# Attention, routing and the first expert tiles reordered in a one-core transformer block with top-2 experts

### Which function is being tuned?

```python
x = L0_attn_x                                  # (2, 1024, 128) float32
mod = (_silu(L0_c) @ L0_wmod).reshape(2, 6, 1, -1)
sa, ca, ga, sb, cb, gb = (mod[:, i] for i in range(6))   # ga, gb: sign kept, size at least 0.25
h = _layernorm(x) * (1 + ca) + sa
# attention part: a linear recurrence along the sequence
h = h @ W_in.T + b_in
s = s * decay + B_p * h[t];  y[t] = C_p * s    # for t in sequence order
x = x + ga * (_layernorm(y @ W_out.T + b_out) * gamma + beta)
# experts: top 2 of 8 for every token
h = _layernorm(x) * (1 + cb) + sb
logits = (h @ gate_w + gate_b) / 0.9           # softmax over the two highest
expert_out = gelu(h @ w1[e] + b1[e]) @ w2[e] + b2[e]     # w1 (8, 128, 512), w2 (8, 512, 128)
x = x + gb * (_layernorm(sum_over_two(prob * expert_out)) * ln_g + ln_b)
```

### Which lines change?

The diff rewrites what comes before the expert tiles and interleaves their first twelve with the routing of the last two chunks:

- W_out takes the factors of the recurrence and is centred over its columns, and one product gives the mixed rows twice, with the gain and without it. Squares of the latter, summed by ScalarE, are the variance, and no mean is taken. The input bias is added by TensorE, and the scan reads the product from PSUM.
- The standard deviations of the first three norms are square roots on ScalarE and reciprocals on VectorE, in place of powers on GpSimd.
- The logits come from turned rows of the residual stream, with gate weights that hold the modulation, and are scaled by the reciprocal deviation afterwards.
- Chunk 0 is routed before chunk 1's residual; chunks 2 and 3 are ranked together, between early expert steps. The first two parts of the tile table are worked out on one partition, without a product on TensorE.
- The first-layer weights of tiles 0 to 11 are brought by DMA within SBUF; from tile 12 on VectorE copies them, three tiles ahead.

The core of the diff, with the orders of GpSimd, VectorE and TensorE (the second `for t in range(ALL_TILES)` of VectorE now starts at 12):

```diff
-AHEAD = 2
+AHEAD = 3
...
-GATE_TURN = 2
+GATE_TURN = 3
+TABLES_BY = 12
+TURN_AT = 9
+BY_DMA = 12
+LAST_CHUNK_AT = 3
...
+            def load_weights(t, w):
+                after(sp, s_gelu, 2 * (t - U + 1))
+                sp.dma_start(w1_now[:, t % U], w_flat[:, bass.ds(w + W1, F + FB)]).then_inc(s_w1_in[t % U], 16)
...
                             then(t - first)
+                    for t in early:
+                        load_weights(t, w[t - start])
...
             pool.wait_ge(s_rows, 16)
             affine_row(0, BETA, mix_b)
-            affine_row(0, GAMMA, mix_g)
-            pool.wait_ge(s_aff, 2)
-            first_residual(0)
-            inverse_root(NORM_MIX, 0)
-            first_residual(1)
-            nc.gpsimd.iota(send[:, :, :, P:P + 1].bitcast(U32), [[TOP, ALL_SLOTS], [1, TOP], [0, 1]], base=0,
-                           channel_multiplier=ALL_SLOTS * TOP)
-            nc.gpsimd.memset(send[:, :, :, P + 1:], 0.0).then_inc(s_const, 1)
-            inverse_root(NORM_X1, 0)
-            inverse_root(NORM_MIX, 1)
-            first_residual(2)
-            inverse_root(NORM_MIX, 2)
-            first_residual(3)
-            inverse_root(NORM_X1, 1)
-            inverse_root(NORM_MIX, 3)
-            dispatch(0, range(0, 2))
-            inverse_root(NORM_X1, 2)
-            dispatch(0, range(2, SLOTS))
-            dispatch(1, range(0, 2))
-            inverse_root(NORM_X1, 3)
-            dispatch(1, range(2, SLOTS))
+            pool.wait_ge(s_rowb, 1)
+            for c in range(CHUNKS):
+                first_residual(c)
+            dispatch(0)
+            dispatch(1)
             dispatch(2)
-            dispatch(3)
             for t in range(ALL_TILES):
+                if t == LAST_CHUNK_AT:
+                    dispatch(3)
...
+            def make_variance(c):
+                for t in range(SLOTS):
+                    if t % 2 == 0:
+                        act.wait_ge(s_o, 2 * c + t // 2 + 1)
+                    n = c * SLOTS + t
+                    ins = nc.scalar.activation(mixed[:, n], mixed_rows(t, 1), ACT.Square, scale=P ** -0.5,
+                                               accum_out=var_mix[:, n:n + 1])
+                ins.then_inc(s_var, 1)
+                deviation(NORM_MIX, c, var_mix[:, slots_of(c)], c + 1, s_var)
...
+            def inverse(i, c, centred=False):
+                s = slots_of(c)
+                dve.wait_ge(s_std[i], c + 1)
+                nc.vector.reciprocal(rstd[:, i, s], std[:, i, s]).then_inc(s_rstd[i], 1)
+                dve.wait_ge(s_rstd[i], c + 1)
+                if not centred:
+                    nc.vector.scalar_tensor_tensor(offset[:, i, s], moments[:, i, s, 0], -1.0, rstd[:, i, s],
+                                                   ALU.mult, ALU.mult).then_inc(s_offset[i], 1)
...
-                nc.vector.tensor_scalar(clamped[:, i], clamped[:, i], 0.25, None, ALU.max).then_inc(s_setup, 1)
-                dve.wait_ge(s_setup, before + 3)
+                k = set_up(ins)
+                dve.wait_ge(s_setup, k)
+                k = set_up(nc.vector.tensor_scalar(clamped[:, i], clamped[:, i], 0.25, None, ALU.max))
+                dve.wait_ge(s_setup, k)
                 nc.vector.scalar_tensor_tensor(gates[:, i], sign2[:, i], 1.0, clamped[:, i], ALU.subtract,
                                                ALU.mult).then_inc(s_gates, 1)
             def scan(c):
...
+            def make_x1(c):
+                inverse(NORM_MIX, c, centred=True)
+                dve.wait_ge(s_res1, c + 1)
                 for t in range(SLOTS):
                     n = c * SLOTS + t
-                    ins = nc.vector.scalar_tensor_tensor(scaled[:, t], ps_o[c % 2][:, t * D:(t + 1) * D],
-                                                         moments[:, NORM_MIX, n, 0:1], mix_g[:, batch_of(c)],
...
+                b = batch_of(c)
+                nc.vector.tensor_tensor(scaled_logits[:], ps_logit[:, 0:SLOTS * E].rearrange("p (t e) -> p t e", e=E),
+                                        rstd[:, NORM_X1, slots_of(c)].unsqueeze(2).to_broadcast([P, SLOTS, E]),
+                                        ALU.mult).then_inc(s_scaled, 1)
+                dve.wait_ge(s_scaled, c + 1)
+                nc.vector.tensor_tensor(logits[:, slots_of(c)], scaled_logits[:],
...
+                if t < BY_DMA:
+                    return
...
+            nc.vector.tensor_tensor(mix_g[:], gates[:, 0], row[:, GAMMA * D:(GAMMA + 1) * D].unsqueeze(1).to_broadcast(
+                [P, BATCHES, D]), ALU.mult).then_inc(s_aff, 1)
+            scan(0)
+            apply_gain(0)
+            x_stats(1)
+            dve.wait_ge(s_gate_p, 1)
+            nc.vector.tensor_copy(gate_c[:], ps_gate[:, 0]).then_inc(s_gate_c, 1)
+            nc.vector.tensor_tensor(logit_b[:], ps_gate[:, 1], row[:, GATE_B:GATE_B + E].unsqueeze(1).to_broadcast(
+                [P, BATCHES, E]), ALU.add).then_inc(s_gate_c, 1)
+            inverse(NORM_X, 1)
+            make_x1(0)
             x_stats(2)
-            x_stats(3)
-            make_gates(0)
-            scan(0)
-            mix_stats(0)
-            centre_mixed(0)
-            scan(1)
-            make_x1(0)
-            mix_stats(1)
-            centre_mixed(1)
-            scan(2)
-            scan(3)
-            mix_stats(2)
-            make_x1(1)
+            inverse(NORM_X1, 0)
             make_logits(0)
             pick(0)
             count_here(0)
-            mix_stats(3)
+            scan(1)
+            inverse(NORM_X, 2)
             rank(0)
-            make_x1(2)
+            x_stats(3)
+            note_pages(0)
+            apply_gain(1)
+            make_x1(1)
+            inverse(NORM_X, 3)
+            scan(2)
+            inverse(NORM_X1, 1)
             make_logits(1)
             pick(1)
             count_here(1)
-            note_holes(0)
             rank(1)
-            note_holes(1)
-            order_pages(0)
+            scan(3)
+            make_x1(2)
+            note_pages(1)
+            inverse(NORM_X1, 2)
             make_x1(3)
             make_logits(2)
-            pick(2)
-            count_here(2)
+            order_pages(0)
+            inverse(NORM_X1, 3)
             find_tiles(0)
-            rank(2)
-            make_table(0)
-            note_holes(2)
-            strike_out(0)
-            order_pages(1)
-            find_tiles(1)
+            make_logits(3)
             dve.wait_ge(s_w, 32)
             for t in range(AHEAD):
                 copy_weights(t)
-            make_logits(3)
-            pick(3)
-            make_table(1)
-            count_here(3)
-            rank(3)
+            pick(2, 2)
+            count_here(2, 2)
+            rank_pages(2, 2)
+            expert_step(0)
+            note_pages(2)
+            expert_step(1)
+            rank_rows(2, 2)
+            expert_step(2)
+            strike_out(0)
+            order_pages(1)
+            expert_step(3)
+            find_tiles(1)
+            expert_step(4)
+            note_pages(3)
             strike_out(1)
+            expert_step(5)
             order_late()
-            for t in range(ALL_TILES):
-                if t == U:
-                    find_tiles(2)
-                    make_table(2)
+            find_late_tiles()
+            expert_step(6)
+            expert_step(7)
+            expert_step(8)
+            expert_step(9)
+            expert_step(10)
+            make_late_table()
+            expert_step(11)
+            for t in range(TABLES_BY, ALL_TILES):
...
             def w_in_product(c):
-                after(pe, s_drive, c)
-                pe.wait_ge(s_hT, c + 1)
-                nc.tensor.matmul(ps_u[:], cols[:, WIN_COL:WIN_COL + P], hT[:, c], start=True, stop=True
-                                 ).then_inc(s_u, 1)
+                after(pe, s_state, c)
+                wide_ones = ones_r[:].unsqueeze(1).to_broadcast([P, SLOTS, P])
+                nc.tensor.matmul(ps_u[:], bin_hi[:], wide_ones, start=True, stop=False)
+                nc.tensor.matmul(ps_u[:], bin_lo[:], wide_ones, start=False, stop=False)
+                for h in range(HALVES):
+                    of = slice(h * HC, (h + 1) * HC)
+                    pe.wait_ge(s_hT, 2 * c + h + 1)
+                    ins = nc.tensor.matmul(ps_u[:, of], cols[:, WIN_COL:WIN_COL + P], hT[:, c, of], start=False,
+                                           stop=(h == HALVES - 1))
+                ins.then_inc(s_u, 1)
...
             def w_out_product(c):
-                if c >= 2:
-                    pe.wait_ge(s_scaled, c - 1)
-                    pe.wait_ge(s_mom[NORM_MIX], c - 1)
+                after(pe, s_x1, c * SLOTS)
+                b = batch_of(c)
+                pe.wait_ge(s_wmix, b + 1)
                 pe.wait_ge(s_state, c + 1)
-                nc.tensor.matmul(ps_o[c % 2][:], ones_r[:], bout_split[:].unsqueeze(1).to_broadcast([P, SLOTS, D]),
-                                 start=True, stop=False)
```

(143 more changed lines are left out.)

582 lines of the change are left out of this document (332 added, 250 removed).

### What did one profiled run look like?

How to read it: one execution, slowest core, us unless ns; L and a number is a source line. 1 busy time by engine, 2 the same in 40 slices (tenths; PEclk the granted TensorE clock), 3 DMA queues, 4 the chain that set the end, 5 groups by cost and what they waited for, 6 DMA issues and landing times.

```text
span 169.6 us, 3708 instructions
## 1 busy us (share of the span) xinstructions
PE 119.0 (70%) x831; PEld 108.5 (64%) x831; DVE 111.1 (66%) x521; ACT 92.3 (54%) x272; POOL 115.9 (68%) x183
## 2 busy tenths in 40 slices
PE   0456946886623644699999999999999999960000
PEld 0452642684522523499899999999999999960000
DVE  0488399799989897764643474356436457788970
ACT  3169634557235214246577677777777789950300
POOL 5449696495587777777777777579998644568440
PEclk9999987995555555557999999999999999996555
DMA  5899999100011111233233323222321774301610
GB/s 148 261 326 301 373 405 388 48 0 0 21 54 37 63 41 46 87 95 104 91 104 85 94 83 107 83 68 70 82 68 50 199 197 129 89 0 38 230 73 30
DMA packets 20946, 20.22 MB, mean 119 GB/s; under 512 B 2226, under 2 KB 17717, under 8 KB 20928
## 3 DMA queue, kind: packets, MB, share of 16 engines
q1 hardware_dynamic: 18656, 15.55, 30.5%
q0 software_dynamic: 2272, 4.46, 7.7%
HBM read 11.62 MB, written 8.84 MB: 121 GB/s over the span
## 4 chain that ended last, share of the span: by engine, by line
PE 47%; POOL 14%; DVE 12%; issue 7%; DMA 2%; ACT 2%; DVEq 0%; POOLq 0%; SPq 0%
PE ps_h L1284 20%; PE ps_y L1296 19%; POOL sorted_rows L540 9%; PE ps_t L1274 3%; PE ps_y L1184 2%; DVE xn L1042 2%; DVE stats L739 2%; DVE state L802 1%; POOL returned L548 1%; DMA sorted_rows<-send,place_u 1%; POOL rstd L497 1%; POOL rstd L509 1%; DMA tile_in<-sorted_rows 1%; PE ps_h L1197 1%; ACT drive L626 1%
## 5 line engine op out<-in xcount | busy, mean ns | idle before, releaser
L548 POOL DMA_INDIRECT returned<-y_tiles,back x39 | 39.0, 999 | 17.7 <-DVE y_tiles L1001 7.4
L700 ACT ACTIVATE hid<-ps_h,w_now 128x128 f32<-128x128 f32 x156 | 44.8, 368 | 6.9 <-PE ps_h L1284 5.5
L1284 PE MATMUL ps_h<-tile_T,w_now 128*128 128x128 f32 x312 | 42.9, 282 | 0.0
L1296 PE MATMUL ps_y<-w_all,hid 128*128 x312 | 41.8, 278 | 0.0
L540 POOL DMA_INDIRECT sorted_rows<-send,place_u x32 | 32.0, 1001 | 11.5 <-issue 9.4
L1284 PEld LDWEIGHTS ps_h<-tile_T,w_now 128*128 128x128 f32 x312 | 39.7, 199 | 0.0
L1296 PEld LDWEIGHTS ps_y<-w_all,hid 128*128 128x128 f32 x312 | 38.7, 196 | 0.0
L1001 DVE TENSOR_TENSOR y_tiles<-ps_y,w_all 128x128 f32<-128x128 f32 x39 | 11.3, 290 | 25.6 <-PE ps_y L1296 25.6
L1012 DVE COPY w_now<-w_all 128x516 f32 x39 | 19.0, 488 | 7.9 <-issue 7.7
L691 ACT ACTIVATE tile_T<-ps_t 128x128 f32<-128x128 f32 x39 | 10.9, 278 | 14.8 <-PE ps_t L1274 14.4
L497 POOL TENSOR_TENSOR rstd<-var_eps,neg_half 128x4 f32<-128x4 f32 x12 | 12.3, 1029 | 0.9
(11 more groups left out here) (159 smaller groups left out, 201.4 us busy)
## 6 DMA issues: line engine op xcount, KB each, us to landing
w_all<-in_weights SPq DMA_DIRECT2D x1, 4112.0 KB, 25.8
sorted_rows<-pad_row SPq DMA_DIRECT2D x1, 2808.0 KB, 15.9
tile_in<-sorted_rows SPq DMA_DIRECT2D x39, 72.0 KB
send<-returned SPq DMA_DIRECT2D x8, 256.0 KB, 4.0
x_sb<-in_x SPq DMA_DIRECT2D x4, 256.0 KB, 6.5
out<-xn SPq DMA_DIRECT2D x3, 256.0 KB, 2.8
returned<-y_tiles,back POOLq DMA_INDIRECT x39
w_all<-in_b SPq DMA_DIRECT2D x1, 512.0 KB, 16.3
```

The lines of the kernel that those rows point to most:

```text
L548: nc.gpsimd.indirect_dma_start(returned, bass.IndirectOffsetOnAxis(ap=back[:, t:t + 1], axis=0), y_tiles[:, t], None, bounds_check=PLACES ...
L700: ins = nc.scalar.activation(hid[:, k % 2, fb * P:(fb + 1) * P], ps_h[2 * (k % 2) + h][:, i * P:(i + 1) * P], ACT.Gelu, bias=w1_now[:, k % ...
L1284: ins = nc.tensor.matmul(ps_h[2 * (k % 2) + h][:, i * P:(i + 1) * P], w1_now[:, k % U, fb * P:(fb + 1) * P], tile_T[:, k % U], start=True, ...
L1296: ins = nc.tensor.matmul(ps_y[k % 2][:, 0:D], hid[:, k % 2, fb * P:(fb + 1) * P], w_flat[:, bass.ds(w + (W2 + fb * D), D)], start=(fb == 0 ...
```

### How long did it take before?

| What | Value |
|---|---|
| Median of 3 runs | 172.07 us (171.73 to 172.26) |
| Profiled execution: its own time | 171.3 us |
| Its span | 169.6 us |
| TensorE busy | 119.0 us (70%) |
| VectorE busy | 111.1 us (66%) |
| ScalarE busy | 92.3 us (54%) |
| GpSimd busy | 115.9 us (68%) |
| TensorE's mean granted clock | 0.822 |

### Did it help?

The edit cost 3.2% of the run time.

The changed kernel takes 179.26 us, the median of four runs (176.42 to 180.06), and the kernel before took 171.95 us beside it. The ratio is 1.032, with a 95% interval of 1.021 to 1.043. The ratios in this text leave out runs in a slower state that the medians hold, so this one is lower than that of the two medians, 1.043.

What follows compares the result with a forecast made beforehand. The prediction took the expert loop to be bound by TensorE, its start waiting for GpSimd. With 7 us gained, 3 lost to a stall and about one to bubbles, it put 172.1 at 168.5 us, range 162.5 to 175.

Steps and rivals of the forecast that it cites:

- A second term: Among the early expert tiles: about one us lost to bubbles.
- The order of the stages: Ahead of the expert loop: after sixteen dispatches end near 54, the tile table comes last, near 61, then tile 0.
- The front: Before the expert loop: chunk 0 placed at 32, chunk 1 at 44, first tile turned near 65, 7 us earlier.
- TensorE's clock: In the expert loop: some early tiles run at the low clock, as before, 1.71 us a layer against 0.91.
- Joint placement of chunks 2 and 3: Behind two expert steps: places near 73, dispatches end near 97 against 89, 25th return about 129, as before.
- The price behind tile 0: In the expert loop: 3 us lost to a stall near tile 32, about one to bubbles among early tiles.
- a stall near tile 32: Late in the expert loop: loads from tile 32 wait for the 25th return, so TensorE stalls some 3 us.
- The sum: Whole kernel: with 7 us gained, 3 lost to the stall and about one to bubbles, 172.1 becomes 168.5.
- The strongest way to slower: Early tiles: TensorE waits for VectorE and weights; nine low-clock tiles take 3.5 us each; about 178 us; slower 0.22.

### Why was the prediction wrong?

The prediction said 168.5 us, faster with a chance of 0.70, and its range ended at 175. The kernel became slower, 179.26 us. The main cause is that GpSimd's residual adds, moved into one row, hold up short operations of VectorE on the path to the first W_out product; the prediction put this at nothing. A second term, what is lost among the early expert tiles, was put at one us and was 7.1. The order of the stages came as forecast: the tile table was the last thing ahead of tile 0, and there was a stall at tile 32.

**The front.** It forecast chunk 0's places at 32 us, chunk 1's at 44, the tile table at 61, and tile 0 (the first expert tile) turned near 65, 7 us earlier than before. Measured were 37.3, 52.9, 67.4 and 70.9, 1.1 us earlier. This step failed, and it is the main cause of the outcome: GpSimd's four residual adds, which the change puts in one row right behind the first gates, run beside VectorE's four operations on the gain, which multiply W_out and its bias ahead of the first W_out product. The forecast had no term for that. Each of the first three takes about as long as one residual add, and the four take 4.32 us instead of 1.23. TensorE waits 2.20 us meanwhile; its granted clock from 12 to 20 us is 0.64, where it is 1.00 with the residuals moved behind the gain, and the first four W_out products take 2.10 us instead of 1.31. With that one move the kernel took 172.45 us instead of 179.26, and its ratio to the kernel before fell from 1.032 to 1.003, which is 5.0 us. Its front is near the forecast: chunk 0's places at 30.4, chunk 1's at 46.0, the table at 60.5, tile 0 turned at 63.9. In part that is luck, as two stretches were mis-sized against each other in both kernels: from chunk 0 to chunk 1 15.6 us pass where 12 were forecast, and from there to the table 14.5 where 17 were.

The trace before pointed the same way. VectorE's four residual steps of chunk 0 take 2.14 us with one of GpSimd's residual adds beside them, and those of chunk 1 take 1.11 us with none. From the timeline before:

```profile
23.25 2.14 DVE L828 SCALAR_TENSOR_TENSOR x_sb<-scaled,rstd,x_sb 128x128 f32<-128x128 f32 x4
23.28 1.43 POOL L520 TENSOR_TENSOR x_sb<-x_sb,mix_b 128x512 f32<-128x512 f32 x1
...
33.86 1.11 DVE L828 SCALAR_TENSOR_TENSOR x_sb<-scaled,rstd,x_sb 128x128 f32<-128x128 f32 x4
```

The page "SBUF — State Buffer" of the Trainium skill ("SBUF: two separate sides") says that VectorE and GpSimd share a pair of ports under an exclusive lock, held for a whole instruction, and that a VectorE operation in a two-port mode, or with two SBUF inputs while GpSimd reads SBUF, needs it. By that rule each gain operation waits for one residual add of 1.26 us (5.03 us for four), and the trace agrees: the first three start at 13.44, 14.69 and 16.08, and the fourth at 17.35, when the last add has ended. That the delay goes when the adds are moved is shown; that the lock is its mechanism rests on this agreement.

**TensorE's clock.** The prediction expected the low clock in some early tiles, as before, and gave the front none of it. With products of constants, which nobody reads, put into TensorE's longest waits, and the collision of the two engines left in, the changed kernel took 173.40 us (ratio 1.012), with a granted clock of 1.00 from 30 to 40 us instead of 0.60. With the residuals moved as well the products brought nothing more that can be told from the scatter (171.55 against 172.45 us). So collision and clock are not two separate prices: the collision makes one of the waits, and TensorE then does the work behind it mostly at the lower of its two levels, 1.2 GHz (granted clock 0.60 to 0.67 from 12 to 40 us).

**Joint placement of chunks 2 and 3.** It forecast their places near 73, the last row dispatch near 97, and the 25th return near 129. They came at 79.0, 103.4 and 135.9, later by 6 to 7 us, of which the front explains 6. In the kernel with later residuals, where tile 0 is turned near the forecast, the first dispatch for chunk 2 goes at 72.62, the last dispatch of all ends at 96.5, and the 25th return goes at 128.25. So GpSimd's part was forecast rightly. What the forecast did not see is how long TensorE would wait for chunk 2's rows at tile 9.

**The price behind tile 0.** It counted 3 us for a stall near tile 32 and about one for bubbles among the early tiles. The stall was 1.05 us (tile 32 follows tile 31 by 2.94 us instead of 1.89), and with later residuals there is none. The bubbles were 7.1 us by tile 11, counted against the kernel before: tile 9 waits 3.05 us for the rows of chunk 2, and TensorE comes out of that wait at 1.2 GHz, 1.71 us a layer instead of 0.89. This is the second mis-sized term. It is why later residuals alone only reach the kernel before: 8.1 us are gained at tile 0 and 7.7 spent behind it. With the residuals moved and chunk 2 placed ahead of the first expert step, tile 9 has no wait, and the median of four runs was 169.70 us. But tile 9 is turned at 87.43 against 87.56, as TensorE waits 2.51 us earlier on, for chunk 3. That this kernel beats the one before (171.28 us beside it) is not shown.

**The sum.** The terms do not add up to the figure: 172.1 less 7, plus 3, plus 1 is 169.1 us, not 168.5. Nor do they fit its own end of the expert loop, 147 to 148 us against 148.5 before, which would give about 171 us. This is small beside the two terms above.

**The strongest way to slower** named nine early tiles at the low clock, 3.5 us each, and about 178 us. The figure is near the measured one and the way is not, so the nearness is luck: from tile 3 to tile 8 the turns follow one another by 1.9 to 2.1 us.

What stays open is the share of the low clock alone once the collision is gone: the added products then also delayed the work behind them (chunk 0 was placed 2.2 us later), and no run had them fitted to the shorter waits. Nor was the kernel with chunk 2 placed early run with products.

### What carries over to other kernels?

Before work is packed on one engine to clear it from a path, look at what its new neighbours in time read and write: here a row of GpSimd adds was not free, because short VectorE operations on SBUF stood on the path beside it. Work that feeds a serial engine (here the places that feed GpSimd's dispatches) belongs ahead of work that only tidies up: here the late rows cost TensorE a wait of 3.05 us, and the layers behind it ran at the lower clock. When TensorE's waits are filled with constant products, fit them to the waits that are left after other edits.

### What did the runs show of the hardware?

- Beside GpSimd's adds of 128x512 floats (1.26 us each), a VectorE product of two 128x128 tiles took 1.33 us, and a cast of one row of 256 floats 1.23 us; alone they took 0.27 to 0.29 us. They start at GpSimd's pace, one by one, so each of these small operations lost about a whole add. VectorE's scan, which takes one of its inputs from PSUM, took 1.22 us beside the first add, and 1.22 us with no add beside it.
- After a wait of 3.05 us that followed tiles at full clock, TensorE's layers took 1.71 us at first, then 1.36, then 0.89. After a wait of 1.15 us in the front with later residuals the granted clock stayed at 1.00, the level of 2.4 GHz. The page "TensorE: Matmul & The Clock Gate" of the Trainium skill ("Part 1: The HAM clock gate") gives 1.2 and 2.4 GHz as the two levels, and the two layer times, 1.71 and 0.89 us, agree with a factor of about two.
- The mean granted clock says little by itself: 0.822 before and 0.820 after, with 7 us between them, and 0.916 in the kernel with products, which is slower than the one with later residuals alone at 0.854.
